# GpSimd's order in the second loop of a macaron block: residual scalars and res moved within and between passes

## The edit

In each pass t of the second loop GpSimd made, behind the scalars of index 2 of row t-1, the residual scalars and the res of row t+1, and then the scalars of index 1 of row t+2; pass 1 had both row 1 and row 2 to do. Now pass t makes the res of row t first, then the scalars of index 1 of row t+2, then the residual scalars of row t+1. The residual scalars of row 1 are made ahead of the loop.

```diff
             residual_scalars(0, 0)
             res1(0, 0)
+            residual_scalars(1, 1)
             sc1_main(2, 0)
 
             def slot1(t, par):
                 tp, qpar = t - 1, 1 - par
+                now = t < T
                 nxt = t + 1 < T
                 nxt2 = t + 2 < T
                 before = t >= 1
...
-                if t == 1:
-                    residual_scalars(1, 1)
-                    res1(1, 1)
-                    sc1_main(3, 1)
-                    residual_scalars(2, 0)
+                if now:
+                    res1(t, par)
+                if nxt2:
+                    sc1_main(t + 2, par)
                 if nxt:
-                    if t > 1:
-                        residual_scalars(t + 1, qpar)
-                    res1(t + 1, qpar)
-                if t > 1 and nxt2:
-                    sc1_main(t + 2, par)
+                    residual_scalars(t + 1, qpar)
```

## The computation

```python
def ffn(x):                                   # over rows t = 0..7
    for t: f, i = sigmoid(x[t] @ wf.T + c @ uf.T + bf), sigmoid(x[t] @ wi.T + c @ ui.T + bi)
           g = tanh(x[t] @ wc.T + c @ uc.T + bc)
           c = f * c + i * g
    return tanh(x @ wo.T + c_final @ uo.T + bo)
def attn(x):                                  # along the 512 positions
    xn = layernorm(x, ln_w, ln_b); prev = shift(xn, 1)
    k, v, r = (xn * tm + prev * (1 - tm)) @ W.T for each of k, v, r;  r = sigmoid(r)
    S = scan(decay * S + k * v)
    return x + r * (S @ Wo.T)
x = x + 0.5 * ffn(layernorm(x))
x = x + attn(layernorm(x))
x = x + 0.5 * ffn(layernorm(x))
```

## Where the time went without the edit

| | us |
|---|---|
| median of 3 runs | 173.88 (172.16 to 175.41) |
| profiled execution, its own time | 172.88 |
| its span | 171.1 |
| TensorE (PE) busy | 158.0 (92%) |
| VectorE (DVE) busy | 133.1 (78%) |
| ScalarE (ACT) busy | 112.6 (66%) |
| GpSimd (POOL) busy | 106.7 (62%) |
| granted TensorE clock | 1.0 |
| chain that ended last | PE 56%, POOL 20%, issue 11%, DVE 8% |

### One profiled run, no edit

The page is one execution under the profiler, slowest core; times in us unless marked ns, Lnnn a source line. Parts: engine busy times, 40 slices in busy tenths (PEclk is TensorE's granted clock), DMA queues, the critical chain, the costliest instruction groups (busy, mean ns, idle before and its releaser), DMA issues.

```text
span 171.1 us, 2929 instructions
## 1 busy us (share of the span) xinstructions
PE 158.0 (92%) x868; PEld 126.8 (74%) x868; DVE 133.1 (78%) x385; ACT 112.6 (66%) x230; POOL 106.7 (62%) x204
## 2 busy tenths in 40 slices
PE   6998899999999899799969999999999999999991
PEld 2788899998887668378558878787687775767780
DVE  2979999987888569799849969989696795956353
ACT  3558888988636692778099867596794925533560
POOL 1885586667725693888887987888888470410000
PEclk9999999999999999999999999999999999999999
DMA  6930000000000000000000000000000000000066
GB/s 184 353 138 0 6 2 0 2 4 0 0 0 6 0 0 0 0 0 2 4 0 0 0 2 6 0 0 0 0 0 0 4 2 0 2 0 0 9 240 245
DMA packets 2896, 5.18 MB, mean 30 GB/s; under 512 B 448, under 2 KB 448, under 8 KB 2880
## 3 DMA queue, kind: packets, MB, share of 16 engines
q1 hardware_dynamic: 2592, 4.72, 7.8%
q10 hardware_dynamic: 288, 0.27, 0.5%
HBM read 2.89 MB, written 2.10 MB: 29 GB/s over the span
## 4 chain that ended last, share of the span: by engine, by line
PE 56%; POOL 20%; issue 11%; DVE 8%; DMA 2%; ACT 1%; DVEq 0%; POOLq 0%
PE bank L845 11%; PE bank L846 11%; PE bank L847 11%; PE bank L851 7%; POOL ig L447 5%; POOL sc L386 4%; PE bank L1078 4%; PE bank L1118 3%; PE bank L1115 3%; PE bank L1116 3%; POOL sc L355 2%; DMA X<-x 2%; POOL mix L426 1%; PE bank L1136 1%; PE bank L1139 1%
## 5 line engine op out<-in xcount | busy, mean ns | idle before, releaser
L171 ACT ACTIVATE y_rows<-X,sc 128x128 f32<-128x128 f32 x52 | 21.6, 484 | 16.5 <-POOL sc L357 14.2
L845 PE MATMUL bank<-c_hi,wc_hi 128*128 128x256 f32 (+1 forms) x68 | 22.6, 333 | 0.2 <-DVE c_lo L660 0.2
L846 PE MATMUL bank<-c_hi,wc_lo 128*128 128x256 f32 (+1 forms) x68 | 21.7, 319 | 0.0
L847 PE MATMUL bank<-c_lo,wc_hi 128*128 128x256 f32 (+1 forms) x68 | 21.7, 318 | 0.0
L845 PE MATMUL bank<-a_hi,mix_hi 128*128 128x512 f32 (+1 forms) x52 | 20.0, 385 | 0.3 <-DVE a_lo L712 0.3
L846 PE MATMUL bank<-a_hi,mix_lo 128*128 128x512 f32 (+1 forms) x52 | 19.7, 378 | 0.0
L847 PE MATMUL bank<-a_lo,mix_hi 128*128 128x512 f32 (+1 forms) x52 | 19.6, 378 | 0.0
L447 POOL TENSOR_TENSOR ig<-gate 128x256 f32<-128x256 f32 x16 | 12.1, 757 | 10.6 <-ACT gate L220 9.5
L355 POOL TENSOR_TENSOR sc<-sc,minus_half 128x4 f32<-128x4 f32 (+1 forms) x16 | 17.7, 1104 | 1.3
L220 ACT ACTIVATE gate<-bank,v_cols 128x256 f32<-128x256 f32 x42 | 16.6, 467 | 2.2 <-PE bank L847 2.2
L462 POOL TENSOR_SCALAR res<-x,sc 128x128 f32<-128x128 f32 x32 | 16.5, 528 | 1.4 <-issue 1.0
(11 more groups left out here) (150 smaller groups left out, 443.5 us busy)
## 6 DMA issues: line engine op xcount, KB each, us to landing
X<-x SPq DMA_DIRECT2D x8, 256.0 KB, 5.2
out<-X SPq DMA_DIRECT2D x8, 256.0 KB, 2.0
w_t<-weights SPq DMA_DIRECT2D x2, 256.0 KB, 5.2
w_t<-weights ACTq DMA_DIRECT2D x1, 256.0 KB, 3.8
v_cols<-vectors ACTq DMA_DIRECT2D x1, 5.5 KB, 3.1
```

What stands on the lines that cost most here:

```text
L171: i = sc_e.activation(dst[:, n], src[:, n], ACT.Identity, scale=sc[:, ln, par, scale_at, n:n + 1], bias=sc[:, ln, par, bias_at, n:n + 1])
L845: t_e.matmul(dst, w_hi, r_hi, start=start, stop=False, skip_group_check=shared)
L846: t_e.matmul(dst, w_lo, r_hi, start=False, stop=False, skip_group_check=shared)
L847: return t_e.matmul(dst, w_hi, r_lo, start=False, stop=stop, skip_group_check=shared)
```

## A guess before measuring

The prediction took TensorE to bound the kernel in the macaron passes, so only its gaps were worth time. It took 1.85 + 0.31 = 2.2 us off 173.9 us, giving 171.7 us, with a range of 169.4 to 173.4.

## Measured

The edit saved 1.4% of the run time.

| | before | after |
|---|---|---|
| median, us | 173.02 (4 runs, 172.04 to 175.41) | 170.62 (4 runs, 169.88 to 170.71) |
| ratio, 95% interval | | 0.9864 [0.9821, 0.9906] |
| span of the profiled execution, us | 171.1 | 168.8 |
| TensorE busy, us | 158.0 | 157.0 |
| GpSimd busy, us | 106.7 | 108.1 |

The account below looks back on a forecast made before the run.

Parts of the forecast that it names:

- The gap goes whole, 1.85 us, and 0.31 us behind it, 2.2 in all: Pass 2, TensorE ahead of the transposes of y_rows: the whole wait goes, 1.85 + 0.31 = 2.2 us.
- The second term: Pass 2, transposes of y_rows to first gate product: 2.11 us against 1.80 in pass 3, a further 0.31 us to gain.
- The res of row 2 and the residual scalars of row 1 both leave the backlog, 2.72 and 1.7 us: GpSimd's work of pass 1: both blocks leave, GpSimd is free by about 78.6 us, the scalars ready at about 81.
- The second block: GpSimd, residual scalars of row 1: 1.7 us taken out of pass 1 by moving them ahead of the loop.
- Filling the idle stretch ahead of the loop delays nothing: GpSimd ahead of the loop: the residual scalars of row 1, 1.7 us, fit into 2.83 us idle without delay.
- GpSimd opens a gap of TensorE only once: Macaron passes: GpSimd matters only where it makes TensorE stand, which it does once, in pass 2, for 1.85 us.
- Later passes gain nothing: Passes after pass 2: no such gap, scalars already come first before and after, so nothing more is gained.
- The product ig might come late and turn the gain into a loss: Passes 2 to 5: ig 1 us late beyond its slack makes TensorE wait for c_lo, 4 us in all, 175.7 us; slower by over 2%: 0.03.

## Review

### Why the prediction was right

The main cause of the gain is a single gap of TensorE in pass 2 of the second loop, ahead of the transposes of y_rows. They waited for ScalarE, which waited for the third layer norm's scalars of row 1 (four short steps on GpSimd), which stood in GpSimd's program behind the res of row 2, the normalised row for an addition at 90.6 us. Moving that res alone behind the scalars closed the gap (171.04 us). Of the 1.85 us, 0.82 were not the queue itself: the late scalars ran into VectorE's scan, beside which their first step took 1.02 us in place of 0.20, ending with it at 83.60 us. With the change the scalars come at 81.6 us of the trace in place of 85.25, the gap of 1.85 us is gone, and that pass takes 11.83 us from one scan product to the next in place of 14.14. These 2.31 us are the difference of the spans (171.1 to 168.8), and the medians differ by 2.40 us (173.02 to 170.62, ratio 0.9864 [0.9821, 0.9906]).

- **The gap goes whole, 1.85 us, and 0.31 us behind it, 2.2 in all.** It did, with 2.3. The second term came from comparing the stretch behind the gap with the same stretch one pass later; the pass now takes the same 1.80 us there (84.87 to 86.67). It came only with both moves together: with either of the two alone, or the residual scalars left where they were, the stretch kept its 2.11 to 2.12 us. The forecast did not tie it to both. The forecast of 171.7 us stood 1.1 us above the median of 170.62; most of that is the base it was taken from, 173.88 in three runs where four runs gave 173.02.
- **The res of row 2 and the residual scalars of row 1 both leave the backlog, 2.72 and 1.7 us.** The forecast took the two alike, by their lengths, to have GpSimd free at 78.6 us, when the statistics are ready; it was free at 79.03. The term that was mis-sized is the second block. Behind the res of row 1 GpSimd now waits 1.45 us for the statistics of row 3, and it starts the scalars of row 3 only 0.64 us earlier (74.72 in place of 75.36); one step behind them then took 0.77 us in place of 0.20, beside a product of VectorE. This did no harm, since y_rows still ended 1.56 us before TensorE could use it. With the residual scalars alone moved ahead of the loop the trace showed only 0.30 us less in that pass (171.93 us, ratio 0.9963 [0.9918, 1.0008]): the wait was the same 1.45 us, and VectorE's scan held up the awaited scalars as it did before the change (a step of 1.16 us, there one of 1.02). With the change complete but for this move the kernel took 170.82 us, ratio 0.989 [0.9817, 0.9964]. The res of row 2 carries the gain: moved alone, it gave back 1.94 us up to the first gate product.
- **Filling the idle stretch ahead of the loop delays nothing.** Right: the next scalars started at 66.81 us against 66.82.
- **GpSimd opens a gap of TensorE only once.** Not quite. In pass 1 TensorE stands for 0.87 us ahead of its transposes of y_rows, and there too ScalarE waited for GpSimd's scalars: their power of -0.5 took 1.97 us beside the scan in place of 1.01. The change does not touch it, and it is 0.87 us after too, so the forecast did not suffer.
- **Later passes gain nothing.** Right. With the new order in passes 2 and later only, the kernel took 172.44 us, ratio 0.999 [0.9955, 1.0025], and the gap stayed at 1.83 us. It even costs 0.15 us over four passes, which the forecast did not have and whose cause is not shown.
- **The product ig might come late and turn the gain into a loss.** It did not with the change, but the danger was real: where the res of row 2 was moved behind the scalars and the rest of the old order kept, pass 2 made the res of two rows ahead of ig, VectorE waited 1.41 us for ig, and 0.71 us of the gain was given back (171.04 us, ratio 0.9894 [0.9832, 0.9956]). That the full change makes each pass's res in its own pass keeps ig in time.

The route to this forecast is the one that the Trainium skill gives in "Perfetto Trace Analysis", section "Optimization Strategy": find the gaps between the slices of the engine that is to be made faster, and what blocks it there. This trace agrees: GpSimd is 1.4 us busier after, and the kernel is faster by the gap of TensorE that went.

### What to carry to other kernels

On an engine that works in program order, look not at how busy it is but at what stands ahead of the one result that the saturated engine waits for; work that is made a pass early is free only while it is not in that place. Do not count what is taken out of such a queue by its length: follow the queue to the next wait for data, which may swallow it, as the wait of 1.45 us did with most of the 1.7 us here, and to the next operation of another engine that holds it up, as the scan did. And check what the moved block now stands ahead of, since moving it alone can open the next wait.

### What the runs showed of the hardware

GpSimd's small steps stretch until an operation of VectorE with two inputs in SBUF is over. VectorE's scan reads two such operands (decay and kv) and takes 1.2 to 1.3 us. GpSimd's steps on 128x4 that normally take 0.20 us took beside it 1.16 us, ending at 82.92 us with the scan ending at 82.94 (residual scalars moved alone), and 0.91 us, ending at 84.43 us with the scan ending at 84.43 (the change without that move).

It is not the scan alone. In the kernel after, a step that began beside the sum for c, whose two inputs (fc and ig) both lie in SBUF, took 0.65 us and ended 0.06 us after it; a step beside the product kv, whose first input lies in PSUM, took its 0.20 us (VectorE and GpSimd, after):

```profile
79.33 0.69 DVE L738 TENSOR_TENSOR c<-fc,ig 128x512 f32<-128x512 f32 x1
79.43 0.65 POOL L353 TENSOR_SCALAR sc<-mv 128x4 f32<-128x4 f32 x1
...
81.13 0.68 DVE L769 TENSOR_TENSOR kv<-bank,k_sb 128x512 f32<-128x512 f32 x1
81.42 0.20 POOL L357 TENSOR_TENSOR sc<-sc 128x4 f32<-128x4 f32 x1
```

So it is in all six traces from 60 us on. 79 of these steps began while VectorE worked on two inputs in SBUF: they took 0.35 to 1.16 us, and each ended within 0.07 us of VectorE's operation. 187 met only operations of VectorE with an input in PSUM, and took 0.19 to 0.20 us each. The other way about, a scan that started beside a res already running took 1.28 us in place of 1.22, and that res 2.65 us in place of 1.8 (row 2, kernel after).

In the regular passes the power of -0.5 in the residual scalars ran beside the scan before the change, and res runs there after it: the mean of that power fell from 1447 to 1008 ns and the mean of one res tile rose from 528 to 669 ns, with 32 tiles against 8 powers, so the collision moved and did not go. GpSimd's groups of instructions between 60 and 150 us, before (line, shapes and count | busy us, mean ns of one | idle before it):

```profile
L462 POOL TENSOR_SCALAR res<-x,sc 128x128 f32<-128x128 f32 x32 | 16.5, 528 | 1.4 <-issue 1.0 <-POOL sc L367 0.4
...
L364 POOL TENSOR_TENSOR sc<-sc,minus_half 128x4 f32<-128x4 f32 x8 | 11.6, 1447 | 0.7
```

The same groups after:

```profile
L462 POOL TENSOR_SCALAR res<-x,sc 128x128 f32<-128x128 f32 x32 | 21.0, 669 | 0.2 <-POOL sc L367 0.2
...
L364 POOL TENSOR_TENSOR sc<-sc,minus_half 128x4 f32<-128x4 f32 x8 | 8.1, 1008 | 0.7
```

The Trainium skill's page "SBUF — State Buffer", section "Who interferes with whom", says that a VectorE instruction with two SBUF inputs contends with a GpSimd instruction that reads SBUF, on a shared pair of ports that is locked exclusively, and that issue order decides who blocks. The 79 steps agree with it: they came second and were held to the end of VectorE's operation. What moving the residual scalars of row 1 ahead of the loop is worth on top of the rest of the change, 0.42 us, fits this: with that move the awaited scalars are done at 81.62 us, ahead of the scan that starts at 81.85, and without that move their last step ends only with the scan.
